# The loads of the next head's query and key stacks, spread over the bias tiles instead of in a row

## The chip, the core and the metric

The kernel runs on one core of one Trainium2 chip. The metric is the device time of one execution in microseconds; 720.01 us is the median of three executions. The program has one launch, and everything below happens inside it. The engines are named as the profile names them: PE (matrix products and transposes), DVE, ACT and POOL (elementwise work), and SP, which does no arithmetic and only waits and issues DMAs here.

## The reference, cut to what matters

One transformer layer with a conditioned layer norm, for B = 2 batches, S = 1024 positions, D = 256 channels and H = 16 heads of 16 channels:

```
x   = ln(src) * (1 + scale) + shift            # scale, shift from the timestep
q, k, v = x @ Wq + bq, x @ Wk + bk, x @ Wv + bv   # split into 16 heads of 16 channels
scores = einsum('bhqd,bhkd->bhqk', q / 4, k) + attention_bias      # 2 x 16 x 1024 x 1024, f32
scores = where(src_mask, -inf, scores)
ctx = softmax(scores) @ v
x   = x + (ctx @ Wo + bo)
out = x + gelu2((ln(x) * g2 + beta2) @ W1 + b1) @ W2 + b2
```

The attention bias is 4 MiB of float32 for each of the 32 pairs of batch and head. It is the bulk of what the kernel reads.

## The kernel before

**Stages.** A first stage (to about 80 us) makes q, k and v. It writes q and k to DRAM as three bf16 parts each (q_parts, k_parts), whose products together stand for the f32 product. The second stage is attention over U = 32 heads, one after the other. The third (from about 590 us) is the output projection and the feed-forward part. The change touches the second stage alone.

**One head** is T = 8 tiles of 128 queries by 1024 keys. For tile t of head u:

- SP loads the bias tile, 512 KB, into slot t of the ring (load_bias, L203). The ring has eight slots, so a slot is refilled once per head.
- POOL adds the mask to it in place (L640), for all tiles but tile 6, whose mask PE adds.
- PE multiplies the stacks of q and k (scores, L770) into a pair of banks. A stack is q_st or k_st for one head: the bf16 parts piled up on the 128 partitions (Q_STACK and K_STACK, L45 and L46), so that one product sums all pairs of parts. Both have two buffers, one per parity of the head.
- DVE adds scores and bias and takes the maximum (shift, L679); ACT takes the exponential (L721); PE transposes the tile (L781); ACT and DVE save the transposes; PE multiplies them by v (values, L794).

**Order on PE.** PE runs two tiles ahead with the scores (LEAD = 2): in head u, step t, it does scores of tile t + 2, then the transposes of tile t, and at odd t the values of two tiles of head u - 1. At t = 6 the scores are those of tile 0 of head u + 1, and these wait for all seven stack loads of head u + 1 (`stacks_in`, L762).

**Order on SP.** The head of SP's program (L618) loads for head u. Before each bias tile it waits until PE has transposed tile t of head u - 1 (`pt_ready`, L621), which frees the slot. So SP's step t of head u runs while PE is at step t of head u - 1. Seven DMAs fill the stacks of one head: three for q (96, 96 and 64 KB) and four for k (64, 64, 96 and 32 KB), each row 2 KB long. SP issues all seven for head u + 1 behind the bias tile 5 of head u, after a wait that the scores of head u - 1 are all done, as these were the last readers of that buffer. SP works its queue in order, so bias tiles 6 and 7 come behind them.

Of the kernel before, what the change touches and what calls it, by code (L numbers as in the profile page):

```python
# [29 lines left out]
HD = D // H  # L30
U = B * H
T = S // P
# [12 lines left out]
Q_STACK = ((0, 0, 3), (3, 0, 3), (6, 0, 2))  # L45
K_STACK = ((0, 0, 2), (2, 0, 2), (4, 0, 3), (7, 2, 3))  # L46
# [28 lines left out]
def layer_kernel(nc, a, out):  # L75


    q_parts = nc.dram_tensor("q_parts", (U, PARTS, HD, S), BF16, kind="Internal").ap()

    k_parts = nc.dram_tensor("k_parts", (U, PARTS, HD, S), BF16, kind="Internal").ap()  # L80
# [3 lines left out]
    with ctx:  # L84
        def sb(name, shape, dt=F32):
            return ctx.enter_context(nc.sbuf_tensor(name, shape, dt))

        def sem(name):
            return ctx.enter_context(nc.semaphore(name))
# [28 lines left out]
        q_st = sb("q_st", [P, 2, S], BF16)  # L118
        k_st = sb("k_st", [P, 2, S], BF16)
# [79 lines left out]
        stacks_in = [sem(f"stacks_in{i}") for i in range(2)]  # L199

        def load_bias(sp, u, t):

            sp.dma_start(ring[:, t, :], a["bias"][u, t * P:(t + 1) * P, :]).then_inc(bias_in[t], 16)  # L203

        def load_stacks(sp, u, parity):

            for src, dst, stack in ((q_parts, q_st, Q_STACK), (k_parts, k_st, K_STACK)):
                for slot, first, end in stack:
                    rows = slice(slot * HD, (slot + end - first) * HD)
                    sp.dma_start(dst[rows, parity, :], src[u, first:end, :, :].rearrange("a d s -> (a d) s"))\  # L210
                      .then_inc(stacks_in[parity], 16)

        def stored_parts(groups):

            return 16 * PARTS * groups
# [45 lines left out]
        def _(sp):  # L261
# [20 lines left out]
            for k in range(B * NG):  # L282
                b, g = divmod(k, NG)
                if k + 1 < B * NG:
                    store_x1(k + 1)
                if k == NG:

                    for s in range(2):
                        for n in range(QK):
                            sp.wait_ge(parts_saved[s][n], stored_parts(NG // 2))  # L290
                    load_stacks(sp, 0, 0)
                    load_stacks(sp, 1, 1)
                for n in range(QK):

                    sp.wait_ge(part3_ready[b], QK * g + n + 1)
                    dst = (q_parts, k_parts)[n // DC]
                    first_head = b * H + (n % DC) * (H // DC)
                    for part in range(PARTS):
                        sp.dma_start(dst[first_head:first_head + H // DC, part, :, g * GN:(g + 1) * GN],
                                     qk_parts[k % 2][:, n, part, :]).then_inc(parts_saved[k % 2][n], 16)  # L300
# [308 lines left out]
        def head_pairs(engine, first, end, emit):  # L609

            assert first % 2 == 0 and end % 2 == 0
            with engine.Fori(0, (end - first) // 2) as i:
                for parity in range(2):
                    emit(2 * i + first + parity, parity)

        @block.sync
        def _(sp):
            def head(u, parity, ahead=True):  # L618
                for t in range(T):

                    sp.wait_ge(pt_ready[1], T + T * u - T + t + 1)  # L621
                    load_bias(sp, u, t)
                    if t == 5 and ahead:

                        sp.wait_ge(scores_ready, T * u)
                        load_stacks(sp, u + 1, 1 - parity)

            for s in range(2):
                for n in range(QK):
                    sp.wait_ge(parts_saved[s][n], stored_parts(NG * B // 2))  # L630
            head(1, 1)
            head_pairs(sp, 2, U - 2, head)
            head(U - 2, 0)
            head(U - 1, 1, ahead=False)
# [632 lines left out]
```

## Time and profile before

| | us |
|---|---|
| median of three executions | 720.01 (719.32 to 720.20) |
| the profiled execution, its own time | 719.79 |
| its span in the trace | 718.0 |
| PE busy | 675.7 (94%) |
| ACT busy | 577.0 (80%) |
| POOL busy | 558.2 (78%) |
| DVE busy | 546.5 (76%) |
| packets of the DMA queue of SP | 71.1% of the span of 16 engines |

The span is that of all recorded instructions; 1.8 us of the execution's own time lie outside it. Busy shares are means over the three stages. The share of the DMA queue is the time its packets took.

### The profile page before, as it was taken

The numbers are of one execution on the slowest core, as the hardware profiler recorded it, in microseconds if no ns is written. First come the engines' busy times: TensorE is split into PE (matmuls) and PEld (weight loads), VectorE is DVE, ScalarE is ACT, GpSimd is POOL, SyncE is SP. The second block draws the span as 40 slices with busy tenths as digits, with TensorE's granted clock in tenths as the row PEclk, the third lists the DMA queues.
The fourth block names the chain that finished last, engine by engine and source line by source line (L and its number), as shares of the span: only waits on it lengthen the run. The fifth ranks groups of instructions, "written<-read, shape, count | busy, mean of one in ns | idle before, by whom it ended". The sixth has DMA issues, their size and how long they took to land.

```text
span 718.0 us, 17425 instructions
## 1 busy us (share of the span) xinstructions
PE 675.7 (94%) x5640; PEld 473.9 (66%) x5640; DVE 546.5 (76%) x1005; ACT 577.0 (80%) x824; POOL 558.2 (78%) x290
## 2 busy tenths in 40 slices
PE   3678879999999999999999999999999998899997
PEld 1336546666666666666666666666666666789897
DVE  4775678888888888888888888888888886576331
ACT  2368678989999899899989989999899996877550
POOL 3124969999999989998989899998999955183490
PEclk9799989999999999999999999999999999999999
DMA  8956589998999999899999999999999870000001
GB/s 273 367 194 207 171 268 317 301 305 289 294 294 286 315 314 298 288 290 301 286 314 315 292 300 295 298 278 303 304 316 300 284 230 7 0 1 30 31 1 59
DMA packets 68445, 172.58 MB, mean 240 GB/s; under 512 B 9409, under 2 KB 26305, under 8 KB 68417
## 3 DMA queue, kind: packets, MB, share of 16 engines
q1 hardware_dynamic: 66304, 164.86, 71.1%
q10 hardware_dynamic: 1152, 4.19, 1.5%
q0 software_dynamic: 960, 3.15, 1.2%
q8 instruction: 17, 0.28, 0.2%
q14 instruction: 12, 0.09, 0.0%
HBM read 161.69 MB, written 10.49 MB: 240 GB/s over the span
## 4 chain that ended last, share of the span: by engine, by line
PE 56%; POOL 24%; issue 7%; DVE 6%; ACT 3%; DMA 2%; DVEq 0%; SPq 0%; POOLq 0%; ACTq 0%
POOL ring L640 23%; PE banks L781 18%; PE banks L770 9%; PE banks L794 9%; PE banks L1196 6%; PE banks L1182 5%; DVE big L697 2%; PE banks L523 2%; PE banks L767 1%; DMA ring<-in_bias 1%; PE banks L1159 1%; DVE ring L679 1%; PE banks L241 1%; PE banks L498 1%; PE banks L580 1%
## 5 line engine op out<-in xcount | busy, mean ns | idle before, releaser
L640 POOL TENSOR_TENSOR ring<-ring,neg_mask 128x1024 f32<-128x1024 f32 x224 | 472.5, 2145 | 39.1 <-DMA ring<-in_bias 39.0
L679 DVE CUSTOM_DVE_ANT_0 ring<-banks,ring 128x1024 f32<-128x1024 f32 x256 | 312.1, 1220 | 72.8 <-issue 59.6
L721 ACT ACTIVATE ring<-ring,neg_max 128x1024 f32<-128x1024 f32 x256 | 294.8, 1152 | 37.8 <-DVE neg_max L679 30.5
L781 PEld LDWEIGHTS banks<-ident,ring 128*128 128x128 f32 x2048 | 237.5, 141 | 66.5 <-DVE big L697 15.2
L781 PE MATMUL banks<-ident,ring 128*128 128x128 f32 x2048 | 269.4, 275 | 4.4 <-DVE big L697 1.7
L742 ACT ACTIVATE big<-banks 128x512 f32<-128x512 f32 x320 | 181.9, 589 | 14.8 <-PE banks L781 14.8
L770 PE MATMUL banks<-k_st,q_st 128*128 128x512 bf16 x512 | 154.1, 383 | 3.9 <-DVE neg_max L679 2.0
L794 PE MATMUL banks<-big,v_st 128*32 128x256 f32 x2048 | 136.4, 385 | 0.0
L697 DVE COPY big<-banks 128x512 f32<-128x512 f32 x192 | 130.9, 682 | 2.6 <-PE banks L781 2.6
L794 PEld LDWEIGHTS banks<-big,v_st 128*32 128x32 f32 x2048 | 53.7, 109 | 43.5 <-issue 21.0
L770 PEld LDWEIGHTS banks<-k_st,q_st 128*128 128x128 bf16 x512 | 42.5, 98 | 52.1 <-DVE neg_max L679 36.2
L931 POOL TENSOR_TENSOR gated_lo<-unsplit,gated_hi 128x512 fp32r<-128x512 f32 x32 | 41.1, 1297 | 42.6 <-ACT gated_hi L1001 41.4
L523 PE MATMUL banks<-big 128*128 128x512 f32 x64 | 33.7, 680 | 7.8 <-DVE big L480 7.0
L654 POOL TENSOR_TENSOR x_b_o<-ctx_all,b_o_row 128x1024 f32<-128x1024 f32 x4 | 9.4, 2352 | 37.0 <-DVE ctx_all L455 20.1
L1099 DVE SCALAR_TENSOR_TENSOR unsplit<-banks,cols,sig 128x512 f32<-128x512 f32 x32 | 23.7, 750 | 16.3 <-ACT sig L996 16.1
L996 ACT ACTIVATE sig<-banks,cols 128x512 f32<-128x512 f32 x32 | 21.9, 689 | 13.3 <-PE banks L1182 13.1
L523 PEld LDWEIGHTS banks<-big 128*128 128x128 f32 x64 | 13.4, 218 | 25.9 <-issue 15.2
L1110 DVE TENSOR_TENSOR v_all<-banks,v_all 128x512 f32<-128x512 f32 x8 | 5.5, 689 | 26.1 <-PE banks L1196 21.3
L1001 ACT ACTIVATE gated_hi<-unsplit 128x512 fp32r<-128x512 f32 x32 | 20.0, 625 | 3.3 <-DVE unsplit L1099 3.3
L1182 PE MATMUL banks<-hT_hi,w_hi 128*128 128x512 f32 x64 | 20.0, 393 | 1.6 <-DVE unsplit L1099 1.6
L679 DVE DVE_READ_ACCUMULATOR2_ANT neg_max<- 128x1 f32 x256 | 21.1, 82 | 0.0
L1182 PE MATMUL banks<-hT_lo,w_hi 128*128 128x512 f32 x64 | 19.7, 390 | 0.0
(126 smaller groups left out, 541.7 us busy)
## 6 DMA issues: line engine op xcount, KB each, us to landing
ring<-in_bias SPq DMA_DIRECT2D x248, 512.0 KB, 4.9
q_st<-q_parts SPq DMA_DIRECT2D x64, 96.0 KB, 4.3
ring<-in_bias ACTq DMA_DIRECT2D x8, 512.0 KB, 16.3
k_st<-k_parts SPq DMA_DIRECT2D x64, 64.0 KB, 4.1
k_st<-k_parts SPq DMA_DIRECT2D x32, 96.0 KB, 4.2
ctx_all<-in_x SPq DMA_DIRECT2D x2, 1024.0 KB, 9.3
big<-in_mask SPq DMA_DIRECT2D x2, 1024.0 KB, 20.3
w<-in_W POOLq DMA_DIRECT2D x2, 1024.0 KB, 13.6
```

The lines of the kernel that those rows point to most:

```text
L523: last = nc.tensor.matmul(banks[:, 2 + n % 2, :], w[:, kc, c * P:(c + 1) * P], xT[k % 2][:, kc, :], start=(kc == 0), stop=(kc == DC - 1))
L640: pool.tensor_tensor(ring[:, t, :], ring[:, t, :], neg_mask[:, bass.ds(u // H, 1), t, :].rearrange("p o k -> p (o k)"), ALU.add).then_inc( ...
L679: nc.vector.tensor_tensor_reduce(out=ring[:, t, :], in0=banks[:, s:s + 2, :].rearrange("p b n -> p (b n)"), in1=ring[:, t, :], scale=-1.0, ...
L697: nc.vector.tensor_copy(pts[parity][:, HALF:T, t * P:(t + 1) * P], banks[:, pt_bank(1, t), :].rearrange("p (k q) -> p k q", k=HALF))\
L721: act.activation(ring[:, t, :], ring[:, t, :], ACT.Exp, scale=-1.0, bias=neg_max[:, parity, t:t + 1]).then_inc(probs_ready, 1)
L742: act.activation(pts[parity][:, half * HALF:(half + 1) * HALF, t * P:(t + 1) * P], banks[:, pt_bank(half, t), :].rearrange("p (k q) -> p k ...
L770: last = nc.tensor.matmul(banks[:, s + c, :], q_st[:, parity, t * P:(t + 1) * P], k_st[:, parity, c * 512:(c + 1) * 512], start=t not in P ...
L781: last = nc.tensor.transpose(banks[:, pt_bank(half, t), k * P:(k + 1) * P], ring[:, t, kt * P:(kt + 1) * P], ident[:, :])
L794: last = nc.tensor.matmul(banks[VW * j:VW * (j + 1), 6, 0:QW], v_st[:, parity, kt, :], pts[parity][:, kt, j * QW:(j + 1) * QW], start=(kt ...
L931: pool.tensor_tensor(gated_lo[g][:, f, :], unsplit[:, f % STAGED, :], gated_hi[g][:, f, :].bitcast(F32), ALU.subtract)\
L1182: last = nc.tensor.matmul(banks[:, f % UP_BANKS, :], (w_1_hi, w_1_lo)[left][:, kc, f * P:(f + 1) * P], (hT_hi, hT_lo)[right][b][:, DC * g ...
L1196: last = nc.tensor.matmul(banks[:, UP_BANKS + i, j * D:(j + 1) * D], (gated_hi[g], gated_lo[g])[left][:, f, t * P:(t + 1) * P], (w_2_hi, w ...
```

## The change

The function that loads all seven stacks is split into one that loads the i-th of seven. The two heads that are loaded at the start (heads 0 and 1, L291 and L292) still use all seven in a row. In the steady part, SP's step t of head u issues, behind the bias tile:

- at t = 5, 6 and 7: the three q loads of head u + 1 (the wait on the scores stays at t = 5);
- at t = 0, 1, 2 and 3: the four k loads of head u itself, whose q loads were issued in the head before. Head 1 leaves them out, as its stacks are there already.

```diff
+        def load_stack(sp, u, parity, i):
+
+            src, dst, stack = (q_parts, q_st, Q_STACK) if i < len(Q_STACK) else (k_parts, k_st, K_STACK)
+            slot, first, end = stack[i if i < len(Q_STACK) else i - len(Q_STACK)]
+            rows = slice(slot * HD, (slot + end - first) * HD)
+            sp.dma_start(dst[rows, parity, :], src[u, first:end, :, :].rearrange("a d s -> (a d) s"))\
+              .then_inc(stacks_in[parity], 16)
+
         def load_stacks(sp, u, parity):
-
-            for src, dst, stack in ((q_parts, q_st, Q_STACK), (k_parts, k_st, K_STACK)):
-                for slot, first, end in stack:
-                    rows = slice(slot * HD, (slot + end - first) * HD)
-                    sp.dma_start(dst[rows, parity, :], src[u, first:end, :, :].rearrange("a d s -> (a d) s"))\
-                      .then_inc(stacks_in[parity], 16)
+            for i in range(len(Q_STACK + K_STACK)):
+                load_stack(sp, u, parity, i)
...
-            def head(u, parity, ahead=True):
+            def head(u, parity, ahead=True, keys=True):
                 for t in range(T):
 
                     sp.wait_ge(pt_ready[1], T + T * u - T + t + 1)
                     load_bias(sp, u, t)
-                    if t == 5 and ahead:
+                    if t < len(K_STACK) and keys:
+                        load_stack(sp, u, parity, len(Q_STACK) + t)
+                    if t == T - len(Q_STACK) and ahead:
 
                         sp.wait_ge(scores_ready, T * u)
-                        load_stacks(sp, u + 1, 1 - parity)
+                    if t >= T - len(Q_STACK) and ahead:
+                        load_stack(sp, u + 1, 1 - parity, t - (T - len(Q_STACK)))
...
-            head(1, 1)
+            head(1, 1, keys=False)
```

## Rows read from the trace of the kernel before

**Rows 1.** The page: span and busy time of each engine, with share and instructions.

```profile
span 718.0 us, 17425 instructions
PE 675.7 (94%) x5640; PEld 473.9 (66%) x5640; DVE 546.5 (76%) x1005; ACT 577.0 (80%) x824; POOL 558.2 (78%) x290
```

**Rows 2.** Busy time by stretch: the steady heads, then one head each (us, instructions, clock, DMA).

```profile
120.00:574.50 454.50, 452.98 (x4256) 304.47 (x4254) 390.47 (x691) 413.30 (x576) 425.77 (x203) 1.00 0.93 299
...
305.72:321.55 15.83, 15.78 (x152) 10.58 (x149) 13.57 (x24) 14.38 (x21) 15.13 (x8) 1.00 0.90 293
321.55:337.34 15.79, 15.74 (x153) 10.60 (x149) 13.58 (x24) 14.38 (x21) 13.76 (x7) 1.00 0.94 299
```

**Rows 3.** Timeline of PE (start, duration): head 14, steps 3 to 6.

```profile
316.40 1.07 PE L794 MATMUL banks<-big,v_st 128*32 128x256 f32 x16
317.40 0.60 PE L767 MATMUL banks<-neg_mask,ident_bf 128*128 128x512 bf16 x2
317.84 0.59 PE L770 MATMUL banks<-k_st,q_st 128*128 128x512 bf16 x2
318.27 1.04 PE L781 MATMUL banks<-ident,ring 128*128 128x128 f32 x8
319.15 0.59 PE L770 MATMUL banks<-k_st,q_st 128*128 128x512 bf16 x2
319.58 1.04 PE L781 MATMUL banks<-ident,ring 128*128 128x128 f32 x8
320.55 1.07 PE L794 MATMUL banks<-big,v_st 128*32 128x256 f32 x16
321.55 0.61 PE L770 MATMUL banks<-k_st,q_st 128*128 128x512 bf16 x2
```

**Rows 4.** Timeline of SP's queue in the same stretch and on to step 6.

```profile
316.63 4.48 SPq L203 DMA_DIRECT2D ring<-in_bias  x3
321.31 1.27 SPq L210 DMA_DIRECT2D q_st<-q_parts  x3
322.68 1.80 SPq L210 DMA_DIRECT2D k_st<-k_parts  x4
324.72 0.35 SPq L203 DMA_DIRECT2D ring<-in_bias  x1
```

**Rows 5.** Single issues at 316.63, 320.8, 321.31 and 324.2 us: KB, us to landing.

```profile
ring<-in_bias SPq DMA_DIRECT2D x1, 512.0 KB, 4.3
...
ring<-in_bias SPq DMA_DIRECT2D x1, 512.0 KB, 5.9
...
q_st<-q_parts SPq DMA_DIRECT2D x1, 96.0 KB, 4.7
...
k_st<-k_parts SPq DMA_DIRECT2D x1, 32.0 KB, 4.9
```

**Rows 6.** Landing times in 120 to 570 us: k loads, q loads, bias tiles.

```profile
DMA to landing us min/median/max: 3.3/4.2/6.0
...
DMA to landing us min/median/max: 3.6/4.3/5.0
...
DMA to landing us min/median/max: 3.2/4.9/7.6
```

**Rows 7.** DMA rate: bias tiles alone (297 to 302 us), then with stacks (292.6 to 295).

```profile
DMA packets 494, 1.82 MB, mean 364 GB/s; under 512 B 50, under 2 KB 50, under 8 KB 494
...
DMA packets 324, 0.55 MB, mean 227 GB/s; under 512 B 95, under 2 KB 95, under 8 KB 324
```

**Rows 8.** Waits in 120 to 574 us: in total, times, longest.

```profile
POOL ring L640 <- DMA ring<-in_bias: 28.6, 29, 2.1
...
DVE ring L679 <- POOL ring L640: 0.2, 1, 0.2
```

**Rows 9.** Timelines of POOL and of DVE: where tile 7 of head 14 passes.

```profile
314.65 14.76 POOL L640 TENSOR_TENSOR ring<-ring,neg_mask 128x1024 f32<-128x1024 f32 x7 [0.70 <-DMA ring<-in_bias]
...
320.32 1.21 DVE L679 CUSTOM_DVE_ANT_0 ring<-banks,ring 128x1024 f32<-128x1024 f32 x1
```

## The prediction

> **What bounds the kernel now.** I read the page first: PE is busy 94% of the span, every other engine 80% or less [rows 1]. That is a mean over three stages, so the second view is the busy time by stretch, cut to the attention heads. From 120 to 574.5 us PE is busy for 452.98 of 454.50 us at the full granted clock (1.00, the 2.4 GHz level), and POOL, the next, for 425.77. Cut to single heads, from the first scores of one to the first scores of the next, they last 15.83 and 15.79 us, and PE is idle for 0.05 us of each [rows 2]. Over the whole stretch PE is idle for 454.50 - 452.98 = 1.5 us. So PE's own work sets the pace, and a DMA that lands earlier or later inside its slack changes nothing.
>
> The third view is the list of waits. The burst of stack loads does leave a mark: POOL waits for a bias tile 29 times, once in each head, 28.6 us in all. But DVE, which reads what POOL writes, waits for POOL once, for 0.2 us [rows 8]. The timelines say why: POOL starts on tile 7 of head 14 at 314.65 and needs 14.76 / 7 = 2.1 us for it, so it is done at 316.8. DVE takes the tile at 320.32, when PE's scores of it (started at 319.15) are out [rows 3, 9]. POOL is 3.5 us ahead there. The wait that the change can remove is not on the path.
>
> **The change part by part.**
>
> *What it removes.* At step 5 SP issues seven stack loads in 1.27 + 1.80 us and a gap, from 321.31 to 324.48 [rows 4]. Bias tile 6 can go only at 324.72. Its slot is free about 1.6 us before that: PE's transposes of tile 6 follow the scores of 321.55 and end near 323.0 (321.55 + 0.44 + 1.04, as rows 3 have it for tile 4). After the change one stack load of about 0.4 us stands there, so bias tile 6 goes some 1.5 us earlier and tile 7 nearly 1 us. Price: nothing. What hides it is POOL's lead of 3.5 us over DVE, and behind it PE at 15.78 of 15.83 us. POOL's idle time of 28.6 / 29 = 1.0 us per head stays, since a head is 15.8 us and seven masks are 14.76; it only moves. Bound on the other side: if all of POOL's wait were on the path, 28.6 us.
>
> *What it adds to the bias tiles 0 to 3.* A k load stands behind each. Their total is 256 KB, which leaves the burst at step 5 instead, so each head moves the same bytes. An added issue of about 0.4 us does not delay the next bias tile: SP has waited for PE before each of them (three issues of 0.35 us spread over 4.48 us) [rows 4]. Price: 0. With 0.43 us of extra transfer ahead of tile 3 (below) POOL would lose 0.4 us of its lead over DVE (3.5 us at tile 7); no DVE wait comes of it.
>
> *What is moved: the k loads lose a head of slack.* This is the part that can cost. Before, the seven loads issued from 321.31 to 324.48 are first read at 337.34 (one head of 15.79 us after 321.55 [rows 2]), 13 us and more ahead. Now the last k load of head 15 is issued behind bias tile 3, and the first scores of head 15 stand at step 6. The window: bias tile 3 is issued at 316.63 [rows 4]. The next issue follows 0.5 us later (bias tile 5 at 316.63 + 4.48 - 0.35 = 320.8, then the q load at 321.31), thus near 317.15. PE reaches the scores of head 15 at 321.55; between lie 1.0 us of values, the masked scores, two tiles' transposes, one of scores and 1.0 us of values, without a gap [rows 3]. The window is 321.55 - 317.15 = 4.4 us.
>
> How long does it take to land? By the median of the k loads 4.2 us, by their ends 3.3 and 6.0; q loads 3.6, 4.3 and 5.0 [rows 6]. The load nearest in kind is the first q load, issued 0.5 us behind bias tile 5 as this one behind tile 3, in a pair of tiles equally far apart: 4.7 us after its issue [rows 5]. It is three times the size. A second way is to add up transfers. Bias tile 3 lands 4.3 us after 316.63, at 320.9 [rows 5]. The third k load (96 KB) now stands ahead of it and the last (32 KB) behind. In the stretch with stacks the queue moved 227 GB/s, 364 with bias tiles alone [rows 7], so 98,304 B cost 0.43 us and 32,768 B 0.14 us: 320.9 + 0.57 = 321.5. So both ways put the landing within 0.3 us of the moment at which PE wants it: by the median 0.2 us early, by the near row (4.7) 0.3 late, by the sum even. As single landings scatter by half a microsecond to either side, I take half of the heads as late, by 0.2 us on average: 0.1 us per head.
>
> Each such delay is paid in full, since PE is idle nowhere in the head where it could be caught up, and all that follows on PE's queue (transposes, then values, and through `pt_ready` SP's next bias load) moves with it. It does not build up: the next k loads are counted from PE's own steps. Heads 2 to 31 are concerned, 30 of them: 30 x 0.1 = 3.0 us. The ends: at or below the median of 4.2 us the cost is 0. I see no gain in it. With 5.0 us, the longest q load, 0.6 us in each head or 18 us. With 6.0 us, the longest k load, 1.6 us in each or 48 us, which would ask that the rarest landing be the rule.
>
> A rule of the Trainium skill speaks against the change. "DMA: Bandwidth & Descriptors", Rules for kernel authors, says to issue a DMA early and wait for it late; here the wait stays and the issue moves from 13 us to 4.4 us ahead. The trace shows no PE wait for a stack load in the steady heads, so it agrees that the early place is free. The same page, Queues, rings and completion order, says that each DMA engine takes its descriptors in ring order, while a later one may finish its write first; by it the last k load waits behind the whole of bias tile 3, which is the sum of 321.5. The rows are less strict: the q load issued at 321.31 lands at 326.0, bias tile 5, issued 0.5 us before it, at 320.8 + 5.9 = 326.7 [rows 5]. If the small load overtakes here too, the cost is nearer 0.
>
> *The rest.* The wait on the scores at step 5 is long met, as before. Heads 0 and 1 load as before. The last head has no q loads to issue but its four k loads, in the count above.
>
> **Sum.** 0 for the burst, 0 for the bias tiles, +3.0 for the last k load: the profiled execution would take 719.8 + 3.0 = 722.8. It stands 0.2 us below the median of the runs shown (720.0), so the prediction is 723.0 us.
>
> **The rivals.**
>
> *Hidden anyway (720 us).* The last k load lands inside 4.4 us in nearly every head: 32 KB lie on each DMA engine only briefly, and the bursts that make the backlog before are gone. For it: the median of 4.2 us, and the q load that overtook its bias tile. Against it: the 32 KB load at 324.2 took 4.9 us, though with a bias tile close behind it [rows 4, 5]. Time: 720.0, within 0.5.
>
> *Late in every head (735 us).* The load waits behind bias tile 3, which itself came later because k loads stand before it. With 5.0 us instead of 4.5 the wait is 0.5 us in each of 30 heads: +15 us. For it: bias tile 5, with stacks behind it, took 5.9 us where tile 3 took 4.3 [rows 5]. Against: six loads followed that tile and only one follows tile 3.
>
> *Faster, through POOL (below 718 us).* POOL's wait once per head is at its last tile, and if its order with DVE did bind, taking 1.0 us off 29 heads would give 720 - 28.6 = 691; that is the price of the whole wait, and a tenth of it still 717. It decides only if POOL's lead over DVE falls to nothing. Rows 8 and 9 speak against it: 0.2 us of DVE wait, 3.5 us of lead.
>
> **How the numbers follow.** Late in about half the heads, +1.5 to +8 us: 0.47. Hidden: 0.35. Late in every head: 0.13. Faster through POOL or something I did not see: 0.05. Repeated measurements of this kernel can tell about 0.2%, 1.4 us, from no change. Then slower holds the first and third, 0.60; same 0.35; faster 0.05. The range leaves out the faster case and the far part of the late one: 719.4 to 732. The likeliest case's own range is 721.5 to 728.
>
> **What would show it.** In the changed trace: heads of 15.8 us and no wait of PE before L770 for k_st if the load is hidden; heads longer by the wait, with PE waiting at each head's first scores for the DMA of k_st, if it is late. Bias tile 6 should be issued about 0.2 us after its slot is free, and POOL's waits for DMA should stay near 1.0 us per head when heads keep their length, whatever tile they fall on. The prediction is wrong if heads become shorter than 15.79 us, if PE waits at another place than the first scores, or if the wait per head is above 0.3 us.

## The result and the profile after

The changed kernel takes 745.78 us (median of four executions, 742.06 to 748.60) against 719.71 us of the kernel before, measured with it. The ratio is 1.036, its 95% interval 1.031 to 1.041: slower by 26 us. The prediction was 723.0 us with a range of 719.4 to 732. The profiled execution took 745.98 us by itself, 26.2 us more than that of before.

The page of the changed kernel; its first lines answer to [rows 1]:

```profile
span 744.1 us, 17439 instructions
PE 678.0 (91%) x5640; PEld 474.5 (64%) x5640; DVE 546.7 (73%) x1005; ACT 580.3 (78%) x824; POOL 559.5 (75%) x290
...
PE 54%; DMA 22%; DVE 8%; issue 7%; POOL 4%; ACT 2%; SPq 2%; DVEq 0%; ACTq 0%
DMA k_st<-k_parts 21%; PE banks L788 20%; PE banks L777 10%; PE banks L1203 6%; PE banks L1189 5%; PE banks L801 5%; DVE big L704 3%; POOL ring L647 2%; PE banks L527 2%; DVE ring L686 2%; SPq L203 2%; PE banks L1166 1%; PE banks L584 1%; PE banks L245 1%; PE banks L502 1%
```

PE does the same work (678.0 us busy against 675.7) in a span that is 26.1 us longer. The two lower lines are the chain that ended last, by engine and by line. A k load stands in it for 21% of the span. (Line numbers are those of the changed kernel: L777 is the scores, L788 the transposes, L801 the values, L686 shift, L647 the mask of POOL; the columns of all views are as before the prediction.)

Busy time by stretch, for two heads from first scores to first scores, answering to [rows 2]:

```profile
317.92:334.63 16.71, 15.85 (x149) 10.60 (x149) 13.58 (x24) 13.93 (x20) 14.61 (x8) 1.00 0.86 273
334.63:351.19 16.56, 15.80 (x148) 10.60 (x149) 13.58 (x24) 14.39 (x21) 14.56 (x8) 1.00 0.85 281
```

Each head is 0.8 us longer, PE's busy time is the same, and the granted clock is 1.00 (2.4 GHz). So the 0.8 us are idle time of PE, not slower work. The DMA share fell from 0.90 and 0.94 to 0.86 and 0.85: the DMA engines as a whole are less busy than before, yet PE waits for one of their loads at one moment. The timeline of PE shows the moment, answering to [rows 3]:

```profile
330.48 1.04 PE L788 MATMUL banks<-ident,ring 128*128 128x128 f32 x8
331.35 0.60 PE L777 MATMUL banks<-k_st,q_st 128*128 128x512 bf16 x2
331.78 1.04 PE L788 MATMUL banks<-ident,ring 128*128 128x128 f32 x8
332.75 1.07 PE L801 MATMUL banks<-big,v_st 128*32 128x256 f32 x16
334.63 0.60 PE L777 MATMUL banks<-k_st,q_st 128*128 128x512 bf16 x2 [0.81 <-DMA k_st<-k_parts]
335.07 1.04 PE L788 MATMUL banks<-ident,ring 128*128 128x128 f32 x8
```

The values end at 333.8 and the first scores of the next head begin at 334.63. SP's queue, answering to [rows 4], and the chain of waits:

```profile
328.84 0.34 SPq L203 DMA_DIRECT2D ring<-in_bias  x1
329.36 0.33 SPq L210 DMA_DIRECT2D k_st<-k_parts  x1
...
336.27 0.34 SPq L203 DMA_DIRECT2D ring<-in_bias  x1
```

```profile
328.84 0.34 SPq L203
...
329.36 5.14 DMA k_st<-k_parts
334.50 0.13 issue
334.63 0.60 PE banks L777 x2
```

The issue is where the prediction had it, 0.52 us behind bias tile 3. The load then takes 5.14 us to land, where 4.4 us were to be had, and PE starts 0.13 us after the landing. The list of waits says that this is the rule, answering to [rows 8]:

```profile
DVE ring L686 <- issue: 78.7, 84, 2.2
POOL ring L647 <- DMA ring<-in_bias: 51.1, 53, 2.2
PEld banks L777 <- DVE neg_max L686: 47.1, 78, 1.4
ACT ring L728 <- DVE neg_max L686: 34.1, 85, 0.6
ACT big L749 <- PE banks L788: 22.2, 53, 1.1
PE banks L777 <- DMA k_st<-k_parts: 22.0, 28, 1.4
```

PE waits for a k load 28 times between 120 and 590 us. Of the 29 steady heads none is shorter than 16.16 us, the median is 16.61 and the mean 16.65, against 15.81 before: 0.84 x 30 = 25.2 of the 26.1 us. The other five waits of the list got longer too; in experiment 1, where PE does not wait for the k load, they are back near those of before (POOL 30.0 us, DVE 58.6).

### The profile page after: what moved, and what is told of

Read it like the earlier page. It is cut to its first block, busy times and chain, and to the rows that moved or that the text cites. A ratio compares the mean times of both kernels' runs of the same rounds, so it can differ in the third digit from the quotient of the medians.

```text
span 744.1 us, 17439 instructions
## 1 busy us (share of the span) xinstructions
PE 678.0 (91%) x5640; PEld 474.5 (64%) x5640; DVE 546.7 (73%) x1005; ACT 580.3 (78%) x824; POOL 559.5 (75%) x290
## 4 chain that ended last, share of the span: by engine, by line
PE 54%; DMA 22%; DVE 8%; issue 7%; POOL 4%; ACT 2%; SPq 2%; DVEq 0%; ACTq 0%
DMA k_st<-k_parts 21%; PE banks L788 20%; PE banks L777 10%; PE banks L1203 6%; PE banks L1189 5%; PE banks L801 5%; DVE big L704 3%; POOL ring L647 2%; PE banks L527 2%; DVE ring L686 2%; SPq L203 2%; PE banks L1166 1%; PE banks L584 1%; PE banks L245 1%; PE banks L502 1%
## 5 line engine op out<-in xcount | busy, mean ns | idle before, releaser
L647 POOL TENSOR_TENSOR ring<-ring,neg_mask 128x1024 f32<-128x1024 f32 x224 | 473.7, 2143 | 65.8 <-DMA ring<-in_bias 64.7
L686 DVE CUSTOM_DVE_ANT_0 ring<-banks,ring 128x1024 f32<-128x1024 f32 x256 | 312.2, 1220 | 99.6 <-issue 85.0
L788 PEld LDWEIGHTS banks<-ident,ring 128*128 128x128 f32 x2048 | 237.9, 141 | 66.5 <-DVE big L704 15.2
L788 PE MATMUL banks<-ident,ring 128*128 128x128 f32 x2048 | 269.9, 275 | 4.8 <-DVE big L704 2.1
L777 PE MATMUL banks<-k_st,q_st 128*128 128x512 bf16 x512 | 153.7, 382 | 28.5 <-DMA k_st<-k_parts 23.1
L801 PE MATMUL banks<-big,v_st 128*32 128x256 f32 x2048 | 136.8, 386 | 0.0
L777 PEld LDWEIGHTS banks<-k_st,q_st 128*128 128x128 bf16 x512 | 42.5, 98 | 78.6 <-DVE neg_max L686 48.3
L801 PEld LDWEIGHTS banks<-big,v_st 128*32 128x32 f32 x2048 | 53.9, 109 | 43.8 <-issue 21.2
L1117 DVE TENSOR_TENSOR v_all<-banks,v_all 128x512 f32<-128x512 f32 x8 | 5.5, 690 | 26.1 <-PE banks L1203 21.3
L686 DVE DVE_READ_ACCUMULATOR2_ANT neg_max<- 128x1 f32 x256 | 21.2, 83 | 0.0
```

The source lines that it names most:

```text
L647: pool.tensor_tensor(ring[:, t, :], ring[:, t, :], neg_mask[:, bass.ds(u // H, 1), t, :].rearrange("p o k -> p (o k)"), ALU.add).then_inc( ...
L686: nc.vector.tensor_tensor_reduce(out=ring[:, t, :], in0=banks[:, s:s + 2, :].rearrange("p b n -> p (b n)"), in1=ring[:, t, :], scale=-1.0, ...
L777: last = nc.tensor.matmul(banks[:, s + c, :], q_st[:, parity, t * P:(t + 1) * P], k_st[:, parity, c * 512:(c + 1) * 512], start=t not in P ...
L788: last = nc.tensor.transpose(banks[:, pt_bank(half, t), k * P:(k + 1) * P], ring[:, t, kt * P:(kt + 1) * P], ident[:, :])
L801: last = nc.tensor.matmul(banks[VW * j:VW * (j + 1), 6, 0:QW], v_st[:, parity, kt, :], pts[parity][:, kt, j * QW:(j + 1) * QW], start=(kt ...
```

## The experiments

Three figures are given for each kernel, worked out from the single issues and landings in its trace as medians over heads 3 to 30. **Tile 3** is the time from the issue of bias tile 3 to its landing. **Last load** is the time from the issue of the last k load until all seven stack loads of the head are in. **Head** is the length from first scores to first scores. These three are of the profiled execution, while the time in the last column is the median of all; for "only the last at 3" and "64 at 0 and 1" the profiled execution was the fastest of seven and of five (723.0 and 726.0 us).

| kernel | stack loads behind tiles 0, 1, 2, 3 (KB) | tile 3 | last load | head | time, us |
|---|---|---|---|---|---|
| before | none | 4.31 | | 15.81 | 719.7 |
| only the last at 3 | 0, 0, 0, 32 | 4.38 | 4.05 | 15.83 | 725.8 |
| 64 at 0 and 1 | 64, 64, 0, 32 | 4.61 | 4.27 | 15.83 | 727.1 |
| 64 at 2 | 0, 0, 64, 32 | 4.73 | 4.39 | 15.99 | 730.2 |
| 96 at 0 | 64 + 96, 64, 0, 32 | 4.91 | 4.59 | 16.14 | 733.5 |
| q load of 96 at 2 | 0, 0, 96, 32 | 5.10 | 4.78 | 16.34 | 736.9 |
| k load of 96 at 2 | 0, 0, 96, 32 | 5.15 | 4.87 | 16.42 | 737.0 |
| **changed** | 64, 64, 96, 32 | 5.38 | 5.06 | 16.61 | 745.8 |
| one more 96 at 0 | 96 + 64, 64, 96, 32 | 5.68 | 5.36 | 16.90 | 755.9 |
| places swapped | 0, 0, 32, 96 | 5.46 | 5.30 | 16.78 | 749.0 |

The kernel before, run beside them, took 721.2 to 721.9 us on the chips of these runs, so times of this table compare by their ratios below.

The seven stack loads of a head add to one semaphore (`stacks_in`), 16 each. The profile gives each of them the time at which its share of the count is reached, whichever load made the increments. So only the last landing of a head, all seven in, is certain; that is the one in the table. Each slot of the ring has a semaphore of its own, and there the landing is that of the tile.

**1. The last k load one tile earlier.**

```diff
-                    if t < len(K_STACK) and keys:
-                        load_stack(sp, u, parity, len(Q_STACK) + t)
+                    for i in {0: (0,), 1: (1,), 2: (2, 3)}.get(t, ()) if keys else ():
+                        load_stack(sp, u, parity, len(Q_STACK) + i)
```

> The last k load (32 KB) goes behind bias tile 2, with the 96 KB one, instead of behind tile 3. Theory 1 (PE pays each microsecond that the last k load is late, and nothing else costs): the window from the issue to PE's first scores grows by the spacing of tiles 2 and 3, 1.3 us, less 0.4 us of SP's issue: 4.4 + 0.9 = 5.3 us, against landing times of 4.6 to 5.8 us in the changed kernel, which should fall by a bias tile's transfer of 1.3 us as tile 3 is no longer ahead. So no wait, heads of 15.8 us, 720 us. Bias tile 3 then tells what the small load behind it costs it: 5.4 us to landing as now if the loads ahead of it (96 KB) are what delays it, 4.4 if it is the one behind. Rival A (spreading itself costs, for instance by more DMA work per byte or by SP, wherever the loads stand): 735 us or more remains.

Measured: 722.1 us beside 721.2, ratio 1.0017 (1.0004 to 1.0031). Nearly the whole loss is gone with one small load moved by one tile, so the deadline is the cause, and spreading as such costs 0.2%, at most 0.3%. The heads are 15.83 us. PE's waits for a k load in this kernel between 120 and 590 us:

```profile
PEld banks L777 <- DMA k_st<-k_parts: 0.4, 1, 0.4
PE banks L777 <- DMA k_st<-k_parts: 0.2, 1, 0.2
```

Tile 3 lands at 5.25 us here with no load behind it; so it is late in the main by what stands ahead of it (4.31 us in the kernel before).

**2. The 96 KB load moved from tile 2 to tile 0.** The edit is the same line, with `{0: (0, 2), 1: (1,), 3: (3,)}`.

> The 96 KB k load goes behind bias tile 0 instead of tile 2; the last, 32 KB, stays behind tile 3. Theory 1a (the last k load waits behind bias tile 3, and tile 3 is late because the 96 KB stand ahead of it): tile 3 lands near 4.6 us instead of 5.4, the last k load near 4.3 instead of 5.1, PE waits 0.1 to 0.2 us per head, 724 us. Rival B (the delay does not come from what stands ahead in the same pair of tiles): 745 us as the changed kernel, tile 3 at 5.3 us.

Measured: 733.5 us, ratio 1.017 (1.014 to 1.021). It lies between the theory's 724 and the rival's 745, and tile 3 at 4.91 us lies between 4.6 and 5.3: a good half of the wait goes, 0.33 of 0.80 us remain. The load ahead does cost, but moving it two tiles back does not take away all of its cost.

**3. The last k load ahead of bias tile 3.** At t = 3 the load and `load_bias` change places, behind the same wait for PE.

> The last k load is issued at the same step but ahead of bias tile 3 instead of behind it, so some 0.5 us earlier and with no 512 KB in front of it but those of tile 2. Theory 1b (the load waits for the transfer of bias tile 3, 1.3 us, ahead of it in the same queue): it lands 1.3 us sooner than in the changed kernel relative to its issue, 3.8 us, and 1.8 us sooner in all; the wait of 0.85 us per head is gone: 720 to 721 us. Rival C (its 5.1 us are its own latency beside any bias tile in flight, whichever was issued first): only the 0.5 us of earlier issue are won, 0.35 us of wait stay: 730 us.

Measured: 721.9 us beside 721.2, ratio 1.0009 (0.9997 to 1.0022), no measurable difference from the kernel before. The load goes 1.04 us earlier in SP's order than in the changed kernel (0.51 us before tile 3 instead of 0.53 after) and lands 4.43 us after its issue. Of the 1.7 us won, 1.04 are the issue and 0.6 the bias tile that no longer stands in front; 1.3 us of transfer had been expected, so the theory has the right sign and half the size. The waits of this kernel:

```profile
PEld banks L779 <- DMA k_st<-k_parts: 0.4, 1, 0.4
PE banks L779 <- DMA k_st<-k_parts: 0.3, 1, 0.3
```

**4. The last k load one tile later,** `{0: (0,), 1: (1,), 2: (2,), 4: (3,)}`.

> The last k load goes behind bias tile 4 instead of tile 3, 2.84 us later in PE's order. Theory 1 (PE pays every microsecond of lateness in full): the window shrinks from 4.4 to 1.5 us; the load follows tile 4, which lands at 4.5 us, so it takes 4.3 to 4.8 us and PE waits 2.8 to 3.3 us in each of 30 heads: 720 + 84 to 99 = 804 to 819 us. Rival D (other engines' slack or the shorter queue absorb part of it): below 790 us.

Measured: 839.6 us, ratio 1.164 (1.159 to 1.169): more than full payment. The first scores come 7.73 us after the issue of tile 3 instead of 4.91, a wait of 2.8 us as worked out. But the head is 19.95 us, 4.1 more than before. The missing 1.3 us go with TensorE's clock: from 200 to 550 us its mean is 0.93 here. The timeline of PE around one such wait, and the busy time before and behind it:

```profile
315.07 0.82 PE L777 MATMUL banks<-k_st,q_st 128*128 128x512 bf16 x2 [2.55 <-DMA k_st<-k_parts]
315.68 1.92 PE L788 MATMUL banks<-ident,ring 128*128 128x128 f32 x8
317.38 1.06 PE L777 MATMUL banks<-k_st,q_st 128*128 128x512 bf16 x2
318.24 1.29 PE L788 MATMUL banks<-ident,ring 128*128 128x128 f32 x8
...
320.90 1.04 PE L788 MATMUL banks<-ident,ring 128*128 128x128 f32 x8
```

```profile
310.00:315.00 5.00, 2.52 (x28) 1.49 (x26) 2.44 (x5) 3.56 (x5) 4.55 (x3) 1.00 0.85 288
315.00:320.00 5.00, 4.93 (x32) 3.75 (x36) 3.35 (x6) 2.41 (x4) 4.38 (x3) 0.66 0.35 120
```

After the idle 2.55 us the granted clock falls (0.66 over five microseconds, so in part at the 1.2 GHz level), and eight transposes take 1.92 us instead of 1.04 before it is back. Not every such wait does it: between heads 3 and 31 the clock falls 22 times in 28 heads, and behind the wait of 2.63 us at 296.66 it stays at 1.00.

**5. Spreading with the late load taken out.** Two stack loads behind each of the tiles 5, 6 and 7, the last behind tile 0 of the next head: `{5: (0, 1), 6: (2, 3), 7: (4, 5)}` of the next head and `{0: (6,)}` of this one.

> Spreading without the late load: two stack loads behind each of the bias tiles 5, 6 and 7, the last k load behind tile 0 of the next head, three tiles earlier than in the changed kernel. The window for the last load is 10 us. Theory 1 (PE sets the pace, the burst in a row never cost anything): heads of 15.8 us, within 0.2% of the kernel before, though bias tiles 6 and 7 are issued sooner. Rival E (the burst did cost POOL and PE something, which the late load hid): faster than the kernel before by 0.2% or more.

Measured: 721.2 us beside 721.8, ratio 0.9995 (0.9983 to 1.0006). The burst in a row cost nothing and spreading it brings nothing. POOL waits for a bias tile 31 times between 120 and 590 us, 31.3 us in all, against 30 times and 30.2 us in the kernel before:

```profile
DVE ring L685 <- issue: 58.1, 89, 1.0
POOL ring L646 <- DMA ring<-in_bias: 31.3, 31, 2.1
```

No line of this list has PE wait for a stack load.

**6. The last k load alone behind tile 3,** the other six behind tiles 5 to 7.

> Six stack loads behind tiles 5 to 7, in pairs; the last k load (32 KB) alone where the changed kernel has it, behind tile 3. Theory 2 (tile 3 and the load behind it are late by the transfer of all k loads issued since tile 0, as the DMA queue does not run empty between the pairs of tiles; 227 GB/s): with 229 KB less ahead the landing comes 1.0 us earlier: tile 3 at 4.3 to 4.4 us, the last load at 4.0 to 4.2 us against a window of 4.4: no wait in most heads, 720 to 722 us. Rival F (a small load behind a bias tile takes 5 us anyway): 745 us.

Measured: 725.8 us beside 721.8, ratio 1.0057 (1.0044 to 1.0070). Landing times came out as expected (4.38 and 4.05 us), but the time is 4 us above the range. The heads are within 0.03 us of before in the profiled execution, itself the fastest of seven (723.0 us). The others, up to 727.5, were not profiled; that they waited more is likely but not shown. A 32 KB load behind the bias tile is on the edge of its window: 0.36 us lie between landing and first scores in the median, and in some heads only 0.13 us, the least that any head of these kernels shows.

**7. Only the two k loads behind tiles 2 and 3.** The two 64 KB loads move to tiles 6 and 7.

> The two 64 KB k loads go back to tiles 6 and 7; the 96 KB one stays behind tile 2 and the last behind tile 3. It splits the late time in two. Theory 2: 131 KB less ahead, at 227 GB/s 0.58 us: of the 0.80 us of wait 0.2 to 0.3 remain, 727 to 729 us, and tile 3 lands at 4.8 us. Rival G (the queue is empty again when tile 2 is issued, so loads behind tiles 0 and 1 cost nothing): tile 3 still at 5.4 us, 745 us.

Measured: 737.0 us, ratio 1.021 (1.019 to 1.023), tile 3 at 5.15 us. Theory 2 falls in its size: taking away the 128 KB behind tiles 0 and 1 won 0.23 us, not 0.58, and the 96 KB alone cost 0.77 us, not the 0.43 us that its share of the transfer comes to. Rival G, no effect at all, falls too.

**8. One more load of 96 KB behind tile 0.**

```diff
+                    if t == 0 and extra:
+                        sp.wait_ge(extra_in, 16 * (u - 1))
+                        sp.dma_start(odd_parts[0:3 * HD, 0, 0:2, :].rearrange("p a s -> p (a s)"),
+                                     q_parts[u, 0:3, :, :].rearrange("a d s -> (a d) s")).then_inc(extra_in, 16)
```

> The changed kernel, and in heads 2 to 29 one more load of 96 KB behind bias tile 0, into a buffer that nobody reads. It doubles the suspected cost at its farthest place. Theory 2: 98 KB more ahead, 0.43 us per head over 28 heads: 745.8 + 12 = 758 us. Rival G: no change, 745.8 us.

Measured: 755.9 us, 10.1 more than the changed kernel, 0.36 us per head. Tile 3 lands 0.30 us later. The two kernels were timed on different chips, so the 10.1 is good to about a microsecond or two. It lies between theory 2 and rival G. Bytes behind tile 0 do reach tile 3, three tiles on; the 0.30 us are the same as in experiment 2, where the 96 KB were moved there (4.91 against 4.61 us in experiment 10). The landing times of the stack loads in this kernel and, below, in the kernels of 6 and 7 and the changed one (200 to 550 us; last column, median us):

```profile
k_st<-k_parts SPq DMA_DIRECT2D x20, 32.0 KB, 5.4
```

```profile
k_st<-k_parts SPq DMA_DIRECT2D x22, 32.0 KB, 4.0
```

```profile
k_st<-k_parts SPq DMA_DIRECT2D x21, 32.0 KB, 4.8
```

```profile
k_st<-k_parts SPq DMA_DIRECT2D x21, 32.0 KB, 5.1
```

**9. The small load behind tile 2, the large one behind tile 3.**

> As the kernel with two k loads behind tiles 2 and 3, but these two change places: the 32 KB one behind tile 2, the 96 KB one behind tile 3. Ahead of tile 3 stand 32 KB instead of 96. There the 96 KB made tile 3 land 0.77 us later (5.15 instead of 4.38 us). Theory 3a (it is bytes, at the 127 GB/s that this makes): tile 3 at 4.6 us; the last load, now three times as large, lands some 0.5 us later than a small one would, near 4.8 us: a wait of 0.5 us per head, 735 us. Theory 3b (it is a price per load, whatever its size): tile 3 at 5.15 us again, the last load at 4.9 us, 737 us. The landing of tile 3 decides, not the time.

Measured: 749.0 us, ratio 1.037 (1.033 to 1.042). Both theories fail. Tile 3 lands at 5.46 us, later than with 96 KB ahead of it. So a load issued 0.43 us behind a bias tile also slows that tile. The 16 increments of tile 3's semaphore show it too: with only 32 KB behind, the first comes at 3.24 us and the last at 4.38; here the first comes at 3.36, hardly later, and the last at 5.46. The kernel before has the same thing unnoticed: tile 5, with the burst behind it, takes 5.78 us in the median and tile 4, with nothing behind it, 4.06. With 32 KB behind it tile 3 loses only 0.07 us (4.38 against 4.31).

**10. The two 64 KB loads behind tiles 0 and 1, none behind tile 2.**

> The two 64 KB k loads behind tiles 0 and 1 as in the changed kernel, none behind tile 2, the last k load behind tile 3; the 96 KB one a head earlier, behind tile 7. Theory 2 in its corrected form (loads behind tiles 0 and 1 are mostly worked off before tile 3; what stands right behind tile 2 costs most): tile 3 lands at 4.5 to 4.6 us, the last load at 4.2 to 4.3, the wait is 0.05 to 0.15 us per head, 722 to 725 us. Theory 2 as it stood (all bytes since tile 0 count alike, 131 KB at 227 GB/s): tile 3 at 4.96 us, the last load at 4.6, a wait of 0.35 us, 731 us.

Measured: 727.1 us, ratio 1.008 (1.006 to 1.011). Tile 3 at 4.61 us and the last load at 4.27 are what the corrected theory said; the time is 2 us above its range, as in experiment 6.

**11 and 12. What the load behind tile 2 costs by size and by place.** A k load of 64 KB there, and a q load of 96 KB, in place of the k load of 96 KB.

> Behind tile 2 stands a k load of 64 KB instead of the one of 96 KB; the last (32 KB) behind tile 3; the other five behind tiles 5 to 7. With nothing behind tile 2 tile 3 lands at 4.38 us, with the 96 KB at 5.15. If the cost grows with the bytes: 2/3 of 0.77, tile 3 at 4.9 us, the last load at 4.6, a wait of 0.3 us per head, 730 us. If it is a price per load: tile 3 at 5.15 us, 737 us. If it belongs to the 96 KB load alone: below 4.6 us, 725 us.

> Behind tile 2 stands the first q load (96 KB, partitions 0 to 47) instead of the k load of 96 KB (partitions 64 to 111); the last k load behind tile 3; the other five behind tiles 5 to 7. If size alone counts: tile 3 at 5.15 us, the last load at 4.9, a wait of 0.6 us, 737 us, as with the k load. If it is the target partitions of the k load, next to those of the last one: tile 3 at 4.6 to 4.8 us, 724 to 729 us.

Measured: 730.2 us (ratio 1.012, 1.005 to 1.020) and 736.9 us (1.021, 1.016 to 1.027). The 64 KB give the 730 us that growth by bytes forecast, but with smaller landings than forecast for it (tile 3 at 4.73 us instead of 4.9, the last load at 4.39 instead of 4.6), so the hit of the time is partly luck. Behind tile 2 stood 0, 64 and 96 KB in kernels that differ otherwise only in which loads stand behind tiles 5 to 7, and the last load took 4.05, 4.39 and 4.78 to 4.87 us. The cost grows with the bytes, somewhat faster than in proportion, and the target partitions make no difference that these runs can tell. A price per load whatever its size is out.

## Why the prediction was wrong, point by point

**Right.** PE bounds the heads and had no slack: every head is longer by what PE waited at its first scores. The burst cost nothing: bias tile 6 now goes 0.16 us after its slot is free (336.27 against 335.07 + 1.04 in the rows above; 0.2 was forecast), and neither this nor experiment 5 made a head shorter. The bias tiles 0 to 3 cost POOL nothing that DVE sees. The place of the loss, the window of 4.4 us, full payment, no build-up from head to head: all as written. The Trainium skill's rule to issue early and wait late ("DMA: Bandwidth & Descriptors", Rules for kernel authors) agrees with the runs: one tile earlier, the wait is gone.

**Wrong: the landing time of the last k load.** The sum put it at 320.9 + 0.57 = 321.47 us, which is 4.32 us after its issue and just in time. It took 5.06 us. By the table above four terms of that step were too small:

- *The 96 KB behind tile 2* stood at 0.43 us, from the 227 GB/s of [rows 7]. With it the last load takes 4.87 instead of 4.05 us, 0.82 us more, and tile 3 alone 5.15 - 4.38 = 0.77 us more.
- *The two 64 KB loads behind tiles 0 and 1* stood at 0; the prediction gives no reason for leaving them out. They cost 4.27 - 4.05 = 0.22 us.
- *The load itself behind tile 3.* 4.3 us for the tile and 0.14 us for 32 KB come to 3.89 us after the issue. Alone, it takes 4.05 us, which is 0.16 us more but still inside the window.
- *The start of PE after the landing* stood at 0. It is 0.13 us.

The first two add up with the load alone: 4.05 + 0.82 + 0.22 = 5.09 against 5.06 us, and for tile 3 4.38 + 0.77 + 0.23 = 5.38, as in the changed kernel. In all 0.39 + 0.22 + 0.16 + 0.13 = 0.90 us were missing. Less the 0.03 us by which the first sum comes out above the measured time and the 0.08 us by which the sum had the load early (4.40 - 4.32), that is 0.79 us; the median head is 0.80 us longer.

The rate of [rows 7] is a mean over all DMA engines, and a tile counts as landed only with the last of its 16 increments. That explains little of the miss: with the 96 KB ahead the last increment of tile 3 comes 0.77 us later, but the mean of the 16 also comes 0.67 us later (4.48 against 3.81).

**Wrong: how the scatter was used.** The middle of the k loads of before (4.2 us) is of loads in another place of the queue, and it made the case "hidden" look near. Half of the heads were taken as late, by 0.2 us; PE waited in nearly all of them, and the wait is well above the 0.3 us that the prediction itself names as the sign that it is wrong. The rival "late in every head" was the one that came true. It had 0.13 and was sized by 0.5 us per head, where the heads became 0.84 us longer on the mean, as it counts from 4.5 us; from the window of 4.4 us its own 5.0 us give 0.6 us and 738 us. The range ended at 732 although that rival's own time was 735.

**Wrong: the load that overtook its bias tile.** The prediction reads from [rows 5] that the q load issued at 321.31 landed at 326.0, before bias tile 5 at 326.7, and counts this for the case "hidden". But this is one of seven loads on one semaphore, so 326.0 is only the time at which 16 increments were in, from whichever loads. Where a load can be told by itself, it never overtakes. In the nine kernels with the last load behind tile 3 it landed at least 0.16 us after the tile in each of heads 3 to 30, and in the changed kernel, where the first q load stands alone behind tile 5, it landed at least 0.18 us after that tile in each. The 4.7 us of the near row is uncertain for the same reason.

**On the ring order.** The rule that the prediction takes from the Trainium skill ("DMA: Bandwidth & Descriptors", Queues, rings and completion order) has the last load wait behind all of bias tile 3. Here it landed 0.2 us after tile 3 in the median (0.53 + 5.06 against 5.38), and moving it ahead of the tile won 0.6 us beyond the earlier issue (experiment 3), so the runs agree in that. But a load issued behind a tile also delays the tile (experiment 9), and these runs do not show how.

**What stays open.** Why 96 KB right behind tile 2 cost 0.8 us at the last landing where their share of the transfer is 0.4, while the same 96 KB behind tile 0 cost 0.30 us. It is not that rows of 2 KB are slow for their size: in the kernel with the k load of 96 KB at tile 2 a packet of 2,048 B took 84 ns in the median (200 to 550 us) and one of 4,096 B 159 ns. That bytes farther back are partly worked off in the gaps between the pairs of tiles fits the rows of the table but the swapped one, where the load behind the tile counts; it was not measured by itself, as were not the single DMA engines. The scatter of experiment 6 among its executions is open too.

## What to carry to other kernels

Before a load is moved later, work out its window against the landing time that it will have in its new place, with every byte added ahead of it, and allow more for the bytes right ahead than the mean rate gives (0.77 us for 96 KB here, where the rate said 0.43). A load that feeds the engine without slack wants a margin: where the last load landed 0.36 us ahead of the first scores in the median of the profiled execution, the kernel lost 0.6% in the median of its runs (experiment 6); with 0.41 and 0.49 us it lost 0.2% and 0.1% (experiments 1 and 3). It cost next to nothing here to issue the load one tile earlier, or ahead of the big load instead of behind it. And the wait that hung on an engine with a lead of 3.5 us over its reader was not worth removing.

## What the runs showed that was not expected

- A 512 KB load is delayed by smaller ones issued after it: tile 5 of the kernel before lands at 5.78 us with the burst behind it, tile 4 at 4.06; tile 3 at 5.46 us with 96 KB behind and 32 ahead of it.
- A PE wait of 0.8 us in each head left the granted clock at 1.00 from 200 to 550 us. One of 2.55 us was followed by a fall: 0.66 over the next five microseconds, 1.92 us for eight transposes instead of 1.04, and 1.3 us on top of 2.8 us of waiting in each head (experiment 4).
